# Cross-attention and expert kernel: stored second-layer bias, sliced first key loads, reordered start and expert results

**Profiler page.** The page is one execution under the profiler, slowest core; times in us unless marked ns, Lnnn a source line. Parts: engine busy times, 40 slices in busy tenths (PEclk is TensorE's granted clock), DMA queues, the critical chain, the costliest instruction groups (busy, mean ns, idle before and its releaser), DMA issues.

```text
span 1235.4 us, 23428 instructions
## 1 busy us (share of the span) xinstructions
PE 1146.3 (93%) x8848; PEld 847.8 (69%) x8864; DVE 900.8 (73%) x1548; ACT 676.0 (55%) x1038; POOL 297.5 (24%) x315
## 2 busy tenths in 40 slices
PE   6889999999999999899999999884999999999996
PEld 5655656656656556566666666463999999999995
DVE  5667978887788788979989988585565665665662
ACT  3354566566575665655655654542565565565561
POOL 7330342423420211412232231242020110210210
PEclk9799999999999999999999999995999999999998
DMA  9113145243241531332352342457645945944810
GB/s 318 43 35 112 27 130 158 71 161 107 93 150 33 163 112 44 113 104 87 87 173 75 87 116 71 138 189 250 225 148 207 321 152 189 330 157 176 314 39 18
DMA packets 84637, 170.59 MB, mean 138 GB/s; under 512 B 9139, under 2 KB 9779, under 8 KB 82624
## 3 DMA queue, kind: packets, MB, share of 16 engines
q1 hardware_dynamic: 80704, 161.15, 40.0%
q0 software_dynamic: 3840, 8.18, 1.8%
HBM read 139.63 MB, written 34.14 MB: 141 GB/s over the span
## 4 chain that ended last, share of the span: by engine, by line
PE 57%; DVE 27%; issue 6%; ACT 4%; DMA 3%; POOL 1%; SPq 1%; DVEq 0%; POOLq 0%; ACTq 0%
PE bank L302 14%; PE bank L304 14%; PE bank L303 14%; DVE negm L1114 10%; PE bank L1689 3%; DVE inv L1174 2%; DMA c_full<-inv_scratch 2%; DVE cT_lo L1193 2%; PE bank L1769 2%; DVE xs L1209 1%; DVE amax L1233 1%; PE bank L1717 1%; PE bank L1585 1%; ACT probs L701 1%; DVE xT_lo L1154 1%
## 5 line engine op out<-in xcount | busy, mean ns | idle before, releaser
L701 ACT ACTIVATE probs<-bank 128x512 f32<-128x512 f32 x256 | 131.8, 602 | 73.3 <-PE bank L1696 73.3
L1114 DVE TENSOR_REDUCE negm<-bank 128x4 f32<-128x512 f32 x256 | 158.5, 682 | 11.3 <-PE bank L1652 10.1
L302 PE MATMUL bank<-tT_hi,w_hi 128*128 128x256 f32 x512 | 145.8, 285 | 1.5 <-DVE tT_lo L1509 1.5
L304 PE MATMUL bank<-tT_hi,w_lo 128*128 128x256 f32 x512 | 145.8, 285 | 0.0
L303 PE MATMUL bank<-tT_lo,w_hi 128*128 128x256 f32 x512 | 145.8, 285 | 0.0
L1503 DVE TENSOR_TENSOR w_lo<-w_raw,w_hi 128x2048 fp32r<-128x2048 f32 x32 | 73.3, 2290 | 71.5 <-ACT w_hi L964 71.5
L672 POOL DMA_INDIRECT out<-y_sb,tok_id x16 | 41.5, 2592 | 340.4 <-DVE y_sb L1535 338.0
L302 PE MATMUL bank<-xT_hi,wq_hi 128*128 128x512 f32 x256 | 108.7, 425 | 6.5 <-DVE xn L1243 3.4
L964 ACT ACTIVATE w_hi<-w_raw 128x2048 fp32r<-128x2048 f32 x32 | 61.2, 1913 | 84.2 <-PE bank L304 84.2
L302 PEld LDWEIGHTS bank<-tT_hi,w_hi 128*128 128x128 f32 x512 | 99.2, 194 | 3.0 <-issue 1.9
L304 PE MATMUL bank<-xT_hi,wq_lo 128*128 128x512 f32 x256 | 101.1, 395 | 0.0
(11 more groups left out here) (252 smaller groups left out, 2608.3 us busy)
## 6 DMA issues: line engine op xcount, KB each, us to landing
w_raw<-in_w SPq DMA_DIRECT2D x64, 1024.0 KB, 11.5
c_full<-inv_scratch SPq DMA_DIRECT2D x60, 256.0 KB, 4.5
xa<-in_x SPq DMA_DIRECT2D x32, 256.0 KB, 5.9
xb<-in_x SPq DMA_DIRECT2D x32, 256.0 KB, 2.8
x_scratch<-xs SPq DMA_DIRECT2D x32, 256.0 KB, 3.1
xa<-x_scratch SPq DMA_DIRECT2D x32, 256.0 KB, 5.1
xb<-x_scratch SPq DMA_DIRECT2D x32, 256.0 KB, 2.9
out<-xn SPq DMA_DIRECT2D x24, 256.0 KB
```

The source lines that it names most:

```text
L302: nc.tensor.matmul(out, a_hi, b_hi, start=start, stop=False)
L304: return nc.tensor.matmul(out, a_lo, b_hi, start=False, stop=stop)
L701: a.activation(probs[:, g, :], st_bank[g][:, :], ACT.Exp).then_inc(exp_done, 1)
L1114: v.tensor_reduce(negm[:, :, g, m], r_bank(m, g)[:, :].rearrange("p (j k) -> p j k", j=NSUB), AX.X, ALU.max, negate=True).then_inc(max_don ...
```

**Old kernel.**

| | us |
|---|---|
| median of 3 runs (lowest, highest) | 1239.06 (1237.12, 1244.24) |
| profiled execution: its own time | 1237.12 |
| profiled execution: span in the trace | 1235.4 |
| TensorE busy (share of the span) | 1146.3 (93%) |
| VectorE busy | 900.8 (73%) |
| ScalarE busy | 676.0 (55%) |
| GpSimd busy | 297.5 (24%) |
| DMA, mean over the span | 138 GB/s |
| granted TensorE clock, mean | 0.977 of full |

**Reference program.**

```python
x = x + L0_xattn(layernorm(x), ctx, ctx, seg_id, Wq, Wkv, Wo)
x = x + L0_ffn(layernorm(x), rhs)          # absmax to int8, product, scales
x = x + L1_xattn(layernorm(x), ctx, ctx)   # ... ctx_heads @ out_w.T + out_b
x = x + L1_ffn(layernorm(x))

# L1_ffn
pos = (jnp.cumsum(oh, axis=0) * oh).sum(-1) - 1
keep = pos < capacity
buf = jnp.zeros((E * capacity + 1, D)).at[slot].set(x)
h = relu(einsum('ecd,edh->ech', buf_e, w1) + b1)
y = einsum('ech,ehd->ecd', h, w2) + b2
out = where(keep, y_flat[slot], x) * scale
```

**Patch.**

- Context and first key weight are loaded in four slices of 128 rows, the first ahead of x, the others behind it; the keys are accumulated slice by slice in four banks (`first_keys`), three slices ahead of the transposes of x and one behind them. The value weight is loaded ahead of the segment ids.
- The first value product goes ahead of the queries, into another bank; the second takes the first one's place. The query weight is split into hi and lo in two halves, behind the split of x. GpSimd's first inverse root goes ahead of its loop of masks; `last_key`, the first `v_copy`, and `x_shifts` of the second step move in VectorE's order.
- The second layer's rows with the output bias added are made at the end of each first-layer step (`add_bias`, in place of `bias_xb`), stored in a second scratch tensor, and loaded from there. The next tail's norm waits for that store.
- `wo_low(1)` moves down in its step. In the experts the second bias is scaled and added to the row in `tok` ahead of the product's end; each row tile has one scaled add behind it, the first released by a semaphore of its own (`e_y0`); the next expert's second product waits for `e_yout`.

```diff
     inv_dram = nc.dram_tensor("inv_scratch", [2, HPC, KC * SUP], fp32, kind="Internal").ap()
+    x2b_dram = nc.dram_tensor("x2b_scratch", [T, D], fp32, kind="Internal").ap()
     x_tiles = x.rearrange("(n p) d -> n p d", p=P)
+    x2b_tiles = x2b_dram.rearrange("(n p) d -> n p d", p=P)
     x2_tiles = x2_dram.rearrange("(n p) d -> n p d", p=P)
     out_tiles = out.rearrange("(n p) d -> n p d", p=P)
...
-        o_done, res_done, xb_biased = sem("o_done"), sem("res_done"), sem("xb_biased")
+        o_done, res_done = sem("o_done"), sem("res_done")
...
 
-            load(ctxT_sb, chunked(ctxT), ld_w["ctx"])
+            def key_rows(k):
+                load(ctxT_sb[:, k, :], ctxT[P * k:P * (k + 1), :], key_load[k])
+                load(wk_stage[0][:, k, :], wkv0[P * k:P * (k + 1), 0:D], key_load[k])
+
+            key_rows(0)
             for j in range(NSUB):
                 load_x(0, j, xa, xa_load)
-            load(wk_stage[0], chunked(wkv0[:, 0:D]), ld_w["wk0"])
+            for k in range(1, KC):
+                key_rows(k)
             load(w_stage, chunked(wq0), ld_w["wq0"])
+            load(wv_stage[0], chunked(wkv0[:, D:2 * D]), ld_w["wv0"])
             load_seg(0)
-            load(wv_stage[0], chunked(wkv0[:, D:2 * D]), ld_w["wv0"])
             sp.wait_ge(consts_ready, 4)
             for dst, src in SMALL:
...
                 sp.wait_ge(res_done, NSUB * (s - 1) + j + 1)
-                load_x(s, j, xb, xb_load)
+                if layer(s) == 0:
+                    load_x(s, j, xb, xb_load)
+                else:
+                    sp.wait_ge(x2b_store[j], 16 * (s - NSUP + 1))
+                    load(xb[:, j, :], x2b_tiles[NSUB * (s - NSUP) + j, :, :], xb_load[j])
 
             def plain_rows(s, j):
...
                 if i == 7:
...
-                    sp.wait_ge(slot_zero, 16 * E * RT)
-                    load(bo_sb, bo1.to_broadcast([P, D]), ld_w["bo"])
...
                             plain_rows(TT, j)
+                    for j in range(NSUB if layer(TT) == 0 else 0):
+                        n = NSUB * TT + j
+                        sp.wait_ge(x2b_done, n + 1)
+                        load(x2b_tiles[n, :, :], xn[:, j, :], x2b_store[j])
                 if real(O):
                     for j in range(NSUB - 1):
...
 
+            x_root(0)
             picks = inv[:, :].rearrange("p (m n) -> p m n", m=KC)
             step(g_.memset(picks, 0.0))
             for g in range(HPC):
...
             g_.memset(negm[:, :, :, :], 0.0).then_inc(consts_ready, 1)
-            x_root(0)
             sets(0)
...
 
-            def bias_xb(s, j):
-                pool.wait_ge(xb_load[j], 16 * (s + 1))
-                if s == NSUP and j == 0:
+            def add_bias(s, j):
+                pool.wait_ge(x2_done, NSUB * s + j + 1)
+                if s == 0 and j == 0:
                     pool.wait_ge(ld_w["bo"], 16)
-                g_.tensor_tensor(xb[:, j, :], xb[:, j, :], bo_sb, ALU.add).then_inc(xb_biased, 1)
+                g_.tensor_tensor(xn[:, j, :], xs0[:, j, 0:D], bo_sb[:, :], ALU.add).then_inc(x2b_done, 1)
 
             def scatter_rows(s):
...
                     tail_root(TT, 1)
-                if real(O) and layer(O) == 1:
-                    for j in range(NSUB):
-                        bias_xb(O, j)
                 if int8_tail:
                     for j in range(NSUB):
                         add_residual(TT, j)
+                    for j in range(NSUB):
+                        add_bias(TT, j)
...
             tail_root(LAST - 2, 1)
-            for j in range(NSUB):
-                bias_xb(LAST - 1, j)
             tail_root(LAST - 1, 0)
-            bias_xb(LAST, 0)
-            bias_xb(LAST, 1)
-            bias_xb(LAST, 2)
             tail_root(LAST - 1, 1)
-            bias_xb(LAST, 3)
             tail_root(LAST, 0)
             scatter_rows(LAST - 2)
...
                 if s <= NSUP:
-                    wait(act, x2_done, NSUB * (s - 1) + j + 1)
+                    wait(act, x2b_store[j], 16 * s)
...
                 wait(act, q_done, KC * NSUP * L)
-                a.activation(wq_hi[:, :, :], w_stage, ACT.Copy, scale=SCALE).then_inc(wq_hi_done, 1)
+                for h in range(2):
+                    a.activation(wq_hi[:, 2 * h:2 * h + 2, :], w_stage[:, 2 * h:2 * h + 2, :], ACT.Copy,
+                                 scale=SCALE).then_inc(wq_hi_done, 1)
 
...
             for j in range(NSUB):
                 x_norm(0, j)
-            wq_high(0)
             for j in range(NSUB):
                 x_high(0, j)
+            wq_high(0)
...
                 if L == 0:
-                    v.tensor_copy(v_sb[:, L, b, :], o_bank[:, :]).then_inc(v_evac, 1)
+                    v.tensor_copy(v_sb[:, L, b, :], (st_bank[0] if b == 0 else o_bank)[:, :]).then_inc(v_evac, 1)
                 else:
                     dve.wait_ge(ld_w["bv"], 16)
                     v.tensor_tensor(v_sb[:, L, b, :], o_bank[:, :], bv_sb[:, :], ALU.add).then_inc(v_evac, 1)
 
             def wq_low(L):
-                dve.wait_ge(wq_hi_done, L + 1)
-                v.scalar_tensor_tensor(wq_lo[:, :, :], w_stage, SCALE, wq_hi[:, :, :].bitcast(fp32),
-                                       ALU.mult, ALU.subtract).then_inc(wq_done, 1)
+                for h in range(2):
+                    two = slice(2 * h, 2 * h + 2)
+                    dve.wait_ge(wq_hi_done, 2 * L + h + 1)
+                    v.scalar_tensor_tensor(wq_lo[:, two, :], w_stage[:, two, :], SCALE, wq_hi[:, two, :].bitcast(fp32),
+                                           ALU.mult, ALU.subtract).then_inc(wq_done, 1)
 
             def wo_low(L):
...
                 dve.wait_ge(o_done, NSUB * s + j + 1)
+                dve.wait_ge(xb_load[j], 16 * (s + 1))
                 if layer(s) == 0:
-                    dve.wait_ge(xb_load[j], 16 * (s + 1))
                     wait(dve, x2_store[j], 16 * s)
+                    wait(dve, x2b_done, NSUB * (s - 1) + j + 1)
                     if s == 0:
                         dve.wait_ge(v_done, 2 * B)
                 else:
-                    dve.wait_ge(xb_biased, NSUB * (s - NSUP) + j + 1)
                     if s < LAST:
                         wait(dve, slot_store[s % 2], 16 * NSUB * ((s - NSUP) // 2))
                     if s in (NSUP, NSUP + 1):
                         dve.wait_ge(x2_store[j], 16 * NSUP)
+                        dve.wait_ge(x2b_done, NT)
                 v.tensor_tensor(xs_of(s)[:, j, 0:D], out_bank(s, j)[:, :], xb[:, j, :], ALU.add).then_inc(res_done, 1)
 
...
             key_sets()
-            wq_low(0)
             for j in range(NSUB):
                 x_low(0, j)
+            wq_low(0)
+            v_copy(0, 0)
             for m in range(KC):
                 k_low(0, m)
             dve.wait_ge(ld_w["small"], 16 * len(SMALL))
             v.tensor_scalar(bq_sb[:, :], bq_sb[:, :], SCALE, 0.0, ALU.mult, ALU.add).then_inc(bias_scaled, 1)
-            last_key()
 
...
                     if i == -1:
-                        v_copy(0, 0)
+                        last_key()
                     if i == 0:
                         k_low(1, 0)
...
                     if fr:
                         q_low(F, 1)
-                    if i == NSUP + 1:
-                        wo_low(1)
                     if oo:
                         c_low(O, 0)
                         c_low(O, 1)
...
                         dequantise(TT, 2)
                         dequantise(TT, 3)
+                    if i == NSUP + 1:
+                        wo_low(1)
...
-                        v_copy(0, 1)
                     if i == 0:
                         k_low(1, 2)
                     if route_tail:
                         place_counts(TT)
                     if fr:
                         q_low(F, 2)
+                    if i == -1:
+                        x_shifts(X)
+                    if fr:
                         row_max(F, 1)
-                    if xx and not route_tail:
+                    if xx and i > -1 and not route_tail:
...
             def results(e):
-                dve.wait_ge(e_y, NU * (e + 1))
                 dve.wait_ge(b2_load, 16 * (e + 1))
                 dve.wait_ge(tok_load, 16 * RT * (e + 1))
                 wait(dve, y_store, 16 * RT * e)
-                for r in range(RT):
-                    v.tensor_tensor(y_sb[:, r, :], y_bank[r][:, :], b2_sb[:, :], ALU.add).then_inc(e_yb, 1)
                 v.tensor_copy(tok_id[:, :], tok[:, :, D].bitcast(i32)).then_inc(e_id, 1)
                 for r in range(RT):
+                    v.scalar_tensor_tensor(tok[:, r, 0:D], b2_sb[:, :], tok[:, r, D + 1:D + 2], tok[:, r, 0:D],
+                                           ALU.mult, ALU.add).then_inc(e_yb, 1)
+                for r in range(RT):
                     dve.wait_ge(e_yb, RT * e + r + 1)
-                    v.scalar_tensor_tensor(y_sb[:, r, :], y_sb[:, r, :], tok[:, r, D + 1:D + 2], tok[:, r, 0:D],
```

(68 more changed lines are left out.)

**Effect.** Run time went down by 0.78%.

The change makes the kernel faster: 1228.49 us median of 8 runs (1225.86 to 1230.3) beside 1236.98 us (1235.35 to 1244.24) for the kernel before in the same comparison. The ratio is 0.9922, 95% interval 0.9902 to 0.9943.

A forecast was written before the change was run, and what follows sets the result against it. TensorE, busy 93% of the span, was taken to bound the kernel. Start 3.6, middle 1 and tail 2.0 us sum to 6.6 us, so 1232.3 us from 1239.1, between 1227 and 1239.5.

The forecast's parts named there:

- 3.6 us at the start: First step: sliced loads, earlier keys and reordered VectorE work end the last maximum at 48 us, not 51.6; 3.6 us gained.
- 1 us in the middle: Second layer: the residual no longer waits for a bias add, about 1 us at the very end of attention.
- 2.0 us at the end: Behind the last product: only one scaled add of 0.65 to 0.75 us stays; 2.0 us gained.
- GpSimd's spare 3.46 us: First layer: GpSimd's idle wait for VectorE takes the four adds; inverse root some 2 us later, which the shift should tolerate.
- the strongest way to the other side: Seven first-layer stages: inverse root 2 to 3 us late, VectorE stalls, 7 x 1.5 us given back, 1243 us; slower 0.08.
- Queries were forecast at 20.3 us: Start: the value product ahead waits for weights near 17 us, so queries start at about 20.3 instead of 21.25.
- one value product leaves the middle: First step, behind the first query product: counted as part of the chain to 48 us, within the 3.6 us gained.

**Why the prediction was right in its total, and where its sum was wrong.**

The forecast was 1232.3 us, a gain of 6.6 us made of 3.6 us at the start, 1 us in the middle and 2.0 us at the end. Measured were 1228.49 us beside 1236.98, 8.5 us between medians, and a ratio of 0.9922, 0.8% faster. The direction and the range held; of the three terms the one for the end was right, the one for the start too large and the one for the middle far too small, and 2 us lost in one step were not in it. That the sum came near is partly luck: the errors at the start and in that step stand against the one in the middle.

**Main cause.** The second layer gets faster because GpSimd's bias adds no longer run beside VectorE's short operations there. While GpSimd adds a 128x512 tile, VectorE operations that read two SBUF tensors and small SBUF copies could last until about the end of the add: a copy of two columns 1.26 us instead of 0.17, a shift of two columns 1.25 instead of 0.15, four products 3.60 instead of 2.50. VectorE is busy 17.2 us less in the changed kernel, and from the reciprocal of the softmax sums ("inverse") of the second layer's second step to that of its seventh it takes 222.5 us instead of 228.1, at a granted clock of 1.00 in both. With the stored bias as the only change it takes 222.4 us. With the bias adds alone put back it takes 226.6 us there and the kernel 1232.16 us; with spare adds on which nothing depends, packed as densely as the real ones, 228.2 and 1233.02 us.

The Trainium skill, SBUF — State Buffer, section "SBUF: two separate sides", tells of a port pair that VectorE and GpSimd share as an exclusive lock for a whole instruction, taken on VectorE's side by operations in a two-port mode, or with two SBUF inputs when the GpSimd instruction reads SBUF, as these adds do. The traces agree: the copy of two columns lasts as long as one GpSimd add, 1.26 us beside adds of 1.29 and 1.00 us beside spare adds of 1.04.

**The middle was mis-sized.** The prediction gave the moved bias add 1 us, "at the very end of attention", since it looked only at who waited for the biased rows. The measured price with the adds put back is 4.0 us over those five steps (226.6 us against 222.5), or 3.7 us between medians. The failed step is reading the price of an operation off the critical path from its waiters alone. The stretched rows were in the trace of before: a copy of 128x2 at 1.26 us beside another of 0.17.

**The first layer didn't pay for it.** The prediction expected GpSimd's spare 3.46 us to take the adds, and the strongest way to the other side was seven stalls of VectorE behind a late inverse root. From the third to the fourth inverse the first layer took 48.4 us before (199.5 to 247.9) and 48.5 after (197.3 to 245.7). From the first to the eighth it took 343.3 us before, 343.8 after and 344.0 with the adds put back in the second layer, so the half microsecond lost there is not the adds' either. The timelines of GpSimd and of VectorE in the changed kernel show why:

```profile
270.05 5.48 POOL L631 TENSOR_TENSOR xn<-xs,bo_sb 128x512 f32<-128x512 f32 x4
275.49 0.25 POOL L546 TENSOR_SCALAR var_eps<-mean_var 128x4 f32<-128x4 f32 x1
```

```profile
270.56 2.46 DVE L1043 BATCH_NORM_STATS2 moments<-xa 128x6 f32<-128x512 f32 x4
272.94 0.41 DVE L1038 BATCH_NORM_AGGREGATE mean_var<-moments 128x2 f32<-128x6 f32 x4
273.26 0.66 DVE L1175 TENSOR_TENSOR qT_lo<-bank,qT_hi 128x512 fp32r<-128x512 f32 x1
273.84 2.48 DVE L1128 TENSOR_REDUCE negm<-bank 128x4 f32<-128x512 f32 x4
276.88 0.16 DVE L1048 SCALAR_TENSOR_TENSOR shift<-mean_var,rstd 128x4 f32<-128x4 f32 x1 [0.57 <-POOL rstd L549]
277.07 0.69 DVE L1224 TENSOR_TENSOR xs<-bank,xb 128x512 f32<-128x512 f32 x1
281.88 0.69 DVE L1175 TENSOR_TENSOR qT_lo<-bank,qT_hi 128x512 fp32r<-128x512 f32 x1 [4.11 <-ACT qT_hi L717]
```

Beside the new adds stand statistics with one SBUF input (2.46 us, as ever) and operations that read PSUM (0.66, 2.48). None is stretched; the statistics beside the adds of the second layer took 2.46 us too. The inverse root comes late by 0.57 us, and VectorE has 4.11 us idle behind the next operation.

**The start was right in where, not in how much.** Queries were forecast at 20.3 us and begin at 20.10. But the last maximum of the first step, forecast for 48 us instead of 51.6, ends at 50.1: 1.5 us gained and not 3.6. The prediction counted it as a gain that one value product leaves the middle. In the kernel before, that product (the first line below) keeps TensorE at work while VectorE takes a maximum. With it gone TensorE waits 3.16 us for VectorE ahead of the third query product, and then runs most of it slowly:

```profile
31.36 3.70 PE L1597 MATMUL bank<-c_raw,xb 128*128 128x512 f32 x8
```

```profile
33.66 0.50 PE L307 MATMUL bank<-xT_hi,wq_hi 128*128 128x512 f32 x1 [3.16 <-DVE qT_lo L1175]
...
35.71 0.63 PE L307 MATMUL bank<-xT_hi,wq_hi 128*128 128x512 f32 x1
...
41.20 0.39 PE L307 MATMUL bank<-xT_hi,wq_hi 128*128 128x512 f32 x1
```

The third product takes 4.6 us (33.66 to 38.27) where the fourth takes 3.1 (39.69 to 42.74); the granted clock was 0.50 (1.2 GHz, the lower of its two levels) from 34.5 to 37.8 us and 1.00 ahead of it and behind it. The wait of 3.16 us stands in all five profiles with the new start, the slow matmuls in three. In the other two (with gapped spare adds, and with the old order of results) the last maximum ends at 48.8 us. So where the clock stays up 2.8 us of the 3.6 come, and the low clock took another 1.3.

Later the clock gave something back: from the first scores to the end of the next query product it takes 5.7 us after (51.52 to 57.26) and 6.8 before (53.49 to 60.28), with a mean granted clock of 0.88 and 0.52 from 45 to 59 us. So the lead grows from 1.5 us at the last maximum to 2.95 us at the inverse. That lead is one profile's: over the five with the new start the first inverse stands between 97.96 and 100.06 us, over the three with the old one between 100.72 and 105.20. With the old start put back the kernel took 1230.78 us, 2.3 us more.

**The tail was right.** Forecast 2.0 us; the traces show 11.3 us cut to 9.1, and the old order of results put back cost 2.1 us by medians with the same 11.3 us tail.

**What the prediction didn't name.** Between the inverses of the ninth and the tenth step, the first two of the second layer, 2.0 us are lost (50.2 us before, 52.2 after). Two things differ: the granted clock in this step is 0.93 instead of 0.97, and the later split of the output weight (`wo_low(1)`), behind which the scores wait up to 3.0 us for maxima. In all five profiles with the late split and the stored bias, two of them with spare adds, the step takes 51.0 to 53.2 us, at clocks of 0.93 to 1.00. With the stored bias alone, the split in its old place and a clock of 1.00 it takes 48.1. That points to a cost of the move. Against it, with the bias adds put back in the second layer, the late split and a clock of 1.00 it takes 49.9 us, no more than the 50.2 before. No run moved the split alone; it stays open.

**What to carry to other kernels.**

An operation on GpSimd has a second price beside its waiters: VectorE operations with two SBUF inputs and small SBUF copies that run beside it can last until it ends. Look for the same small operation with two durations in one trace; the difference is that price. In these traces a place beside statistics and PSUM readers was free. A spare operation on which nothing depends, put where the suspect stood, tells contention from waiting, provided that it is as long as the real one and packed as densely. And compare a stretch of two traces only where their granted clock is the same: here 1.6 us of the 7.2 gained in one stretch were a short low clock in one of them.

**What the runs showed that was not expected.**

- The size of the stretching: VectorE operations of 0.15 to 0.17 us lasted 1.25 us, and 32 adds on GpSimd cost VectorE 17.5 us of busy time in all with the adds put back.
- The density and the length of the adds matter: with a wait between adds of 1.04 us only one of the two small operations was stretched (1.00 and 0.14 us), with adds of 1.29 us back to back both (1.26 and 1.25). The two were not varied apart.
- An idle TensorE and a low clock did not always go together: after the same 3.16 us of waiting, matmuls of 128x512 took 0.63 us instead of 0.39 within 1 us in one profile of the new start, and stayed at 0.39 to 0.40 for the whole product in another.
- It goes the other way too. GpSimd's busy time falls by 25.7 us though it does as many adds: its 16 scatters of expert results took 2.59 us each on average, the longest 7.3 us (913.31 to 920.61) while VectorE split the next weights with two SBUF inputs, and 1.03 us in the new order of results. With the old order put back GpSimd is busy 297.4 us again. The expert layer took 372 us either way, so this cost no time here.
